# Second attention of a four-layer block: the product with the values per single key tile, in four column tiles (two heads by two query halves)

**Profile.** How to read it: one execution, slowest core, us unless ns; L and a number is a source line. 1 busy time by engine, 2 the same in 40 slices (tenths; PEclk the granted TensorE clock), 3 DMA queues, 4 the chain that set the end, 5 groups by cost and what they waited for, 6 DMA issues and landing times. The chain is left out here.

```text
span 1658.2 us, 24969 instructions
## 1 busy us (share of the span) xinstructions
PE 1500.6 (90%) x9349; PEld 565.8 (34%) x9349; DVE 1271.3 (77%) x1743; ACT 1049.6 (63%) x1868; POOL 75.4 (5%) x134
## 2 busy tenths in 40 slices
PE   7999995998677899999999999999999999999866
PEld 3678685444444322222222222222222222222124
DVE  5665656446799899989899988988989989887035
ACT  2321120223666288888888888887888878878851
POOL 0000003001212200000000000000000000000000
PEclk9999998999999699999999999999999999999986
DMA  7624100011000000000000000000000000000000
GB/s 250 241 80 159 80 0 15 27 34 47 20 19 10 8 12 1 1 1 1 1 1 1 1 1 1 1 1 1 1 1 1 1 1 2 1 1 1 0 1 13
DMA packets 31711, 43.06 MB, mean 26 GB/s; under 512 B 4469, under 2 KB 27834, under 8 KB 30714
## 3 DMA queue, kind: packets, MB, share of 16 engines
q1 hardware_dynamic: 31610, 41.69, 7.5%
HBM read 41.16 MB, written 0.52 MB: 25 GB/s over the span
## 5 line engine op out<-in xcount | busy, mean ns | idle before, releaser
L1581 ACT ACTIVATE x_probs<-banks 128x512 f32<-128x512 f32 (+1 forms) x1632 | 847.4, 602 | 165.3 <-PE banks L1518 164.7
L1609 DVE TENSOR_REDUCE x_cmax<-banks 128x2 f32<-128x986 f32 x728 | 831.9, 1182 | 95.2 <-PE banks L1505 70.8
L1518 PE MATMUL banks<-x_qs,kT 64*128 64x512 bf16 (+1 forms) x1632 | 486.6, 384 | 42.1 <-ACT x_probs L1581 23.7
L1533 PE MATMUL banks<-x_probs,v_nat 128*9 128x512 f32 (+1 forms) x3264 | 439.8, 601 | 0.2 <-ACT x_probs L1581 0.2
L1505 PE MATMUL banks<-kT,x_qs 64*128 64x493 bf16 x1456 | 374.2, 376 | 1.3 <-DVE x_cmax L1609 1.3
L1518 PEld LDWEIGHTS banks<-x_qs,kT 64*128 64x128 bf16 (+1 forms) x1632 | 121.3, 93 | 587.2 <-ACT x_probs L1581 539.8
L1214 DVE TENSOR_REDUCE cmax<-banks 128x512 f32 (+2 forms) x208 | 130.6, 667 | 14.5 <-PE banks L1058 12.6
L496 ACT ACTIVATE a_pr<-a_ms,a_nmax 128x6404 f32<-128x6404 f32 x8 | 45.1, 5641 | 148.4 <-DVE a_nmax L393 148.4
L326 PE MATMUL banks<-a_pT,a_ctx 128*128 128x128 f32 (+1 forms) x816 | 109.7, 278 | 4.7 <-DVE a_pT L420 4.7
L420 DVE COPY a_pT<-banks 128x512 f32<-128x512 f32 (+1 forms) x104 | 69.0, 670 | 57.7 <-PE banks L305 57.7
L1505 PEld LDWEIGHTS banks<-kT,x_qs 64*128 64x128 bf16 x1456 | 80.5, 94 | 88.8 <-DVE x_cmax L1609 73.8
(11 more groups left out here) (235 smaller groups left out, 903.3 us busy)
## 6 DMA issues: line engine op xcount, KB each, us to landing
a_ms<-in_fside_1xSxS_dram SPq DMA_DIRECT2D x6, 3202.0 KB, 10.3
a_ms<-in_fside_1xSxS_dram SPq DMA_DIRECT2D x10, 512.0 KB, 5.3
a_chunk<-in_ctx_dram SPq DMA_DIRECT2D x12, 256.0 KB, 4.8
p_chunk<-in_ctx_dram SPq DMA_DIRECT2D x12, 256.0 KB, 2.8
a_ms<-in_fside_1xSxS_dram SPq DMA_DIRECT2D x1, 1154.0 KB, 7.4
m_w<-in_L_ffn_w_gate_dram SPq DMA_DIRECT2D x16, 64.0 KB, 1.8
m_w<-in_L_ffn_w_up_dram SPq DMA_DIRECT2D x16, 64.0 KB, 1.9
m_w<-in_L_ffn_w_down_dram SPq DMA_DIRECT2D x16, 64.0 KB, 1.9
```

What stands on the lines that cost most here:

```text
L1518: pe.matmul(ps[SCB + tile % SB][0:rows, :], kT[64 * i:64 * i + 64, pair_of(w), kt * P:kt * P + rows], qs[64 * i:64 * i + 64, w % 2, 0, :], ...
L1533: mm = pe.matmul(ps[ACC][c:c + VW, :], vn[0:rows, kt, 2 * pair_of(w) + i, :], probs[0:rows, (first + 2 * kk + i) % PB, :], start=(k == 0), ...
L1581: nc.scalar.activation(probs[0:rows, tile % PB, :], ps[SCB + tile % SB][0:rows, :], ACT.Exp).then_inc(probs_ready, 1)
L1609: nc.vector.tensor_reduce(cmax[:, v % 2, :, t, j], big[:, bank:bank + 2, 0:PN], AX_X, ALU.max).then_inc(slot_free, 1)
```

**Timings so far.**

- median of three runs: 1656.43 us (1656.4 to 1659.78)
- the profiled execution's own time: 1659.95 us
- its span in the profile: 1658.2 us
- mean granted TensorE clock: 0.964 of full
- busy: TensorE matmul / weight load: 1500.6 / 565.8 us
- busy: VectorE / ScalarE / GpSimd: 1271.3 / 1049.6 / 75.4 us
- exponentials, ScalarE, 128x512, 1632: 847.4 us busy, 165.3 us idle before them
- reductions of the pieces, VectorE, 728: 831.9 us busy, 95.2 us idle before them
- products with the values, TensorE, 3264 records: 439.8 us busy
- first and last product with the values start at: 584.5 and 1596.0 us

**Computes.**

```python
qh = (q @ Wq.T + bq).reshape(B, Nq, 16, 8).transpose(0, 2, 1, 3)
kh = (k @ Wk.T + bk).reshape(B, Nkv, 16, 8).transpose(0, 2, 1, 3)
vh = (v @ Wv.T + bv).reshape(B, Nkv, 16, 8).transpose(0, 2, 1, 3)
attn = softmax(einsum('bhqd,bhkd->bhqk', qh, kh) * 8 ** -0.5, axis=-1)
out = einsum('bhqk,bhkd->bhqd', attn, vh)
out = out.transpose(0, 2, 1, 3).reshape(B, Nq, 128) @ Wo.T + bo
```

**Change tried.**

`weigh` takes one key tile at a time. The four column tiles now are two heads by two halves of the unit's 512 queries, 256 columns each, so the bank holds final sums in its first 256 columns: the copy by ScalarE has half the columns, the transposes are two in place of four, and VectorE copies the transposed result where it had added partial sums. VectorE takes the reciprocal of the totals two steps later, and the scaling by it is done by GpSimd. Products stand in nearly every step, not in every second one; after the start of a unit two steps take two key tiles each.

```diff
--- before.py
+++ after.py
@@ -1355,6 +1355,7 @@
     MAXB, SCB, ACC = 0, 4, 7
     VW = HD + 1
     LAG = 2
+    HB = BANK // 2
     TURN_AFTER = 5
     OUT_AT = 5
     LAST_TURN = STEPS - KT - 3
@@ -1373,7 +1374,7 @@
         tleft = sb("x_tleft", [P, ROWS_U])
         top0 = sb("x_top0", [P, ROWS])
         tleft0 = sb("x_tleft0", [P, ROWS])
-        oT = sb("x_oT", [P, BANK])
+        oT = sb("x_oT", [P, HB])
         osum = sb("x_osum", [P, ROWS_U, VW])
         rtotal = sb("x_rtotal", [P, ROWS_U])
         ps, big = g["ps"], g["big"]
@@ -1384,7 +1385,8 @@
         slot_full, slot_free = sem("x_slot_full"), sem("x_slot_free")
         unit_maxed = sem("x_unit_maxed")
         scores_ready, probs_ready, pv_done = sem("x_scores"), sem("x_probs_ready"), sem("x_pv")
-        oT_kept, bo_added = sem("x_oT_kept"), sem("x_bo_added")
+        oT_kept, total_inverted, o_done, bo_added = (
+            sem("x_oT_kept"), sem("x_total_inverted"), sem("x_o_done"), sem("x_bo_added"))
         dve_step, pool_step = sem("x_dve_step"), sem("x_pool_step")
 
         block = ctx.enter_context(nc.Block())
@@ -1429,20 +1431,22 @@
             return READY + TOTAL + v - READY + sum(output_at(s) is not None for s in range(LAST_TURN)) + 1
 
         def uses_by_output(w):
+            if w == UNITS - 1:
+                return 2 * UNITS + TOTAL
             step = (w + 1) * KT + OUT_AT
             n = pieces_by(step)
             turns = READY + sum(turned_after(q) is not None for q in range(n)) + (step >= LAST_TURN)
             return n + turns + w + 1
 
         def weighed_at(step):
+
             w, kt = step // KT, step % KT
-            if kt < LAG and w > 0:
-                return w - 1, KT // 2 - 1 + kt
-            if kt == LAG + 2:
-                return w, 0
-            if kt > LAG + 2 and (kt - LAG) % 2:
-                return w, (kt - LAG - 1) // 2
-            return None
+            if kt < LAG:
+                return [(w - 1, KT - LAG + kt)] if w > 0 else []
+            if kt in (LAG + 2, LAG + 3):
+                first = 2 * (kt - LAG - 2)
+                return [(w, first), (w, first + 1)]
+            return [(w, kt - LAG)] if kt > LAG + 3 else []
 
         @block.sync
         def _(sp):
@@ -1451,7 +1455,19 @@
         @block.gpsimd
         def _(pool):
             link = Link(pool, pool_step)
+
+            def divide_output(w):
+                pool.wait_ge(total_inverted, w + 1)
+                qh, head = half_of(w), 2 * pair_of(w)
+                nc.gpsimd.tensor_tensor(
+                    on[:, qh * QT:(qh + 1) * QT, head:head + 2, :],
+                    osum[:, :, 0:HD].rearrange("p (t i) d -> p t i d", i=2),
+                    rtotal[:, :].rearrange("p (t i) -> p t i", i=2).unsqueeze(3).to_broadcast([P, QT, 2, HD]),
+                    ALU.mult).then_inc(o_done, 1)
+
             for v in range(READY, UNITS):
+                if v > READY:
+                    divide_output(v - READY - 1)
                 pool.wait_ge(unit_maxed, v - READY + 1)
 
                 def rows_of(part):
@@ -1466,6 +1482,8 @@
                 link(nc.gpsimd.tensor_copy(rows_of(1), by_head(tleft)))
                 nc.gpsimd.tensor_tensor(rows_of(2), by_head(tleft), rows_of(1), ALU.subtract).then_inc(max_split, 1)
 
+            for w in range(UNITS - READY - 1, UNITS):
+                divide_output(w)
             pool.wait_ge(g["last"].loaded, 16 * g["last"].LOADS)
             nc.gpsimd.tensor_tensor(g["x"][:, :, :], g["x"][:, :, :],
                                     g["last"].bo[:, :, :].to_broadcast([P, ST, D]), ALU.add).then_inc(bo_added, 1)
@@ -1519,27 +1537,26 @@
                           kT[64 * i:64 * i + 64, pair_of(w), kt * P:kt * P + rows],
                           qs[64 * i:64 * i + 64, w % 2, 0, :], start=True, stop=True).then_inc(scores_ready, 1)
 
-            def weigh(w, k):
-
-                kts = [kt for kt in (2 * k, 2 * k + 1) if kt < KT]
-                first = 2 * (w * KT + kts[0])
-                pe.wait_ge(probs_ready, first + 2 * len(kts))
-                if k == 0 and w > 0:
+            def weigh(w, kt):
+
+                first = 2 * (w * KT + kt)
+                rows = tile_rows(kt)
+                pe.wait_ge(probs_ready, first + 2)
+                if kt == 0 and w > 0:
                     pe.wait_ge(oT_kept, w)
-                for kk, kt in enumerate(kts):
-                    rows = tile_rows(kt)
-                    for i in range(2):
-                        c = 32 * (2 * kk + i)
-                        mm = pe.matmul(ps[ACC][c:c + VW, :], vn[0:rows, kt, 2 * pair_of(w) + i, :],
-                                       probs[0:rows, (first + 2 * kk + i) % PB, :],
-                                       start=(k == 0), stop=(kt == KT - 1 - kk), skip_group_check=True)
-                mm.then_inc(pv_done, 2 * len(kts))
+                for i in range(2):
+                    for half in range(2):
+                        c = 32 * (2 * half + i)
+                        mm = pe.matmul(ps[ACC][c:c + VW, 0:HB], vn[0:rows, kt, 2 * pair_of(w) + i, :],
+                                       probs[0:rows, (first + i) % PB, half * HB:(half + 1) * HB],
+                                       start=(kt == 0), stop=(kt == KT - 1), skip_group_check=True)
+                mm.then_inc(pv_done, 2)
 
             def turn_output(w):
                 pe.wait_ge(oT_kept, w + 1)
                 bank = take_slot()
-                for t in range(QT):
-                    mm = pe.transpose(ps[bank][:, t * P:(t + 1) * P], oT[:, t * P:(t + 1) * P], ident[:, :])
+                for j in range(HB // P):
+                    mm = pe.transpose(ps[bank][:, j * P:(j + 1) * P], oT[:, j * P:(j + 1) * P], ident[:, :])
                 mm.then_inc(slot_full, 1)
 
             turn(0)
@@ -1556,10 +1573,10 @@
                 score(step, 1)
                 if output_at(step) is not None:
                     turn_output(output_at(step))
-                if weighed_at(step) is not None:
-                    weigh(*weighed_at(step))
-            for k in range((KT - LAG) // 2, KT // 2 + 1):
-                weigh(UNITS - 1, k)
+                for w, kt in weighed_at(step):
+                    weigh(w, kt)
+            for kt in range(KT - LAG, KT):
+                weigh(UNITS - 1, kt)
             turn_output(UNITS - 1)
 
         @block.scalar
@@ -1568,7 +1585,7 @@
                 act.wait_ge(pv_done, 2 * KT * (w + 1))
                 if w > 0:
                     act.wait_ge(slot_full, uses_by_output(w - 1))
-                nc.scalar.activation(oT[:, :], ps[ACC][:, :], ACT.Copy).then_inc(oT_kept, 1)
+                nc.scalar.activation(oT[:, :], ps[ACC][:, 0:HB], ACT.Copy).then_inc(oT_kept, 1)
 
             for step in range(STEPS):
                 w, kt = step // KT, step % KT
@@ -1576,8 +1593,8 @@
                 for i in range(2):
                     tile = 2 * step + i
                     act.wait_ge(scores_ready, tile + 1)
-                    if kt % 2 == 0 and i == 0:
-                        wait(act, pv_done, tile + (4 if kt < KT - 1 else 2) - PB)
+                    if i == 0:
+                        wait(act, pv_done, tile + 2 - PB)
                     nc.scalar.activation(probs[0:rows, tile % PB, :], ps[SCB + tile % SB][0:rows, :], ACT.Exp
                                          ).then_inc(probs_ready, 1)
                 if kt == LAG and w > 0:
@@ -1617,20 +1634,17 @@
                                         AX_X, ALU.max).then_inc(unit_maxed, 1)
 
             def output(w):
-                link.sync()
+
+                wait(dve, o_done, w)
                 bank = next_slot()
-                nc.vector.tensor_reduce(
-                    osum[:, :, :].rearrange("p (t i) d -> p t i d", i=2),
-                    ps[bank][:, :].rearrange("p (t k i d) -> p t i d k", t=QT, k=2, i=2)[:, :, :, 0:VW, :],
-                    AX_X, ALU.add).then_inc(slot_free, 1)
-                dve.wait_ge(slot_free, uses[0])
-                link(nc.vector.reciprocal(rtotal[:, :], osum[:, :, HD]))
-                qh, head = half_of(w), 2 * pair_of(w)
-                link.add(nc.vector.tensor_tensor(
-                    on[:, qh * QT:(qh + 1) * QT, head:head + 2, :],
-                    osum[:, :, 0:HD].rearrange("p (t i) d -> p t i d", i=2),
-                    rtotal[:, :].rearrange("p (t i) -> p t i", i=2).unsqueeze(3).to_broadcast([P, QT, 2, HD]),
-                    ALU.mult))
+                nc.vector.tensor_copy(
+                    osum[:, :, :].rearrange("p (f j i) d -> p f j i d", f=2, j=2),
+                    ps[bank][:, 0:HB].rearrange("p (j f i d) -> p f j i d", j=2, f=2, i=2)[:, :, :, :, 0:VW]
+                ).then_inc(slot_free, 1)
+
+            def invert_total(w):
+                dve.wait_ge(slot_free, uses_by_output(w))
+                nc.vector.reciprocal(rtotal[:, :], osum[:, :, HD]).then_inc(total_inverted, 1)
 
```

(3 more changed lines are left out.)

**Estimate beforehand.** Two almost equal loops were taken to bound the second attention: ScalarE with TensorE (2.37 us) and VectorE (2.36 us). Savings of 57, 9 and 5 us, about 70 in all, gave 1587 us, range 1570 to 1625.

**Effect.** Faster: a run takes 5.9% less time than it did.

The kernel took 1560.12 us (median of four runs; 1557.81 to 1562.99) against 1658.11 us before (median of four; 1656.4 to 1661.15): a ratio of 0.9408, 95% interval 0.9383 to 0.9433. The profiled execution took 1558.58 us, with a span of 1556.8 us.

A forecast was written before the change was run, and what follows sets the result against it.

The forecast's parts named there:

- 0.55 us for the shorter product: Second attention, TensorE: about 0.43 us of streaming plus 0.12 to set up, giving about 1.1 us a step with a piece.
- The feared 0.75 us a product: Strongest way to slower: doubled loads make TensorE need 1.3 us a step, kernel about 1730 us; chance of slower 0.08.
- VectorE's 95 us of idle time: Second attention, mostly steps without a piece and unit ends: two slots bridge it, so 57 us go.
- the unit ends: VectorE's wait of 1.96 us at unit ends: some 2 us expected to stay at each.
- The last 58 steps: Steps without pieces in the second attention: fall from 1.185 to 1.03 us each, 9 us less.
- the scaling and its waits: VectorE's work in the second attention: loses the scaling (0.22) and waits, about 0.35 us a unit, 5 us.
- VectorE alone would set the pace: Steps with pieces after the change: TensorE needs about 1.1 us a step, under VectorE's 1.18.
- VectorE takes 2.36 us for two pieces (2 x 1182 ns): Second attention before the change: VectorE's loop for two pieces, almost equal to the 2.37 us of ScalarE and TensorE.
- two loops of almost equal length: Second attention before: ScalarE and TensorE take 2.37 us for two steps, VectorE 2.36 us for two pieces; both bound it.
- the 71 us of my sum: Whole kernel: 57 us of VectorE's idle time, 9 of the last steps, 5 of VectorE's work; given as about 70 us.

**Why the prediction was right in its direction and too small in its size.**

The main cause of the outcome: before the change a product of two key tiles held TensorE for 0.98 us in every second step, longer than the three score banks could bridge, so that ScalarE idled 0.31 us and two steps took 2.37 us whatever VectorE did; a product of 0.55 us in every step removes this, and a step with a piece takes about 1.09 us. The sum at such a place in the kernel before, with the exponentials that follow:

```profile
1547.09 2.06 ACT L1581 ACTIVATE x_probs<-banks 128x512 f32<-128x512 f32 x4 [0.30 <-PE banks L1518]
```

The first of four exponentials, begun at 1544.72 and 0.60 us long, gave its bank back at 1545.32. From there ScalarE had work until 1546.78, for 1.46 us. TensorE began the next score 0.06 us later and the product 0.31 us behind that; the product held it for 0.98 us, and 0.42 us after the start of the following score ScalarE could go on. That makes 1.77 us, 0.31 too many. With a product of 0.55 us the same sum gives an estimated 1.34 us, and nothing is missing.

With the products put back in pairs, and everything else of the change left in, the kernel took 1643.1 us, against 1560.1 with the whole change and 1658.1 without it. With the old form of the product merely cut in halves over two steps, and nothing else changed, it took 1585.3 us, against 1659.9 us for the kernel before in the same comparison.

The mechanism of the gain was forecast. Point by point, the forecast first and what came behind it:

- *TensorE would need 0.55 us for the shorter product and about 1.1 us a step.* Right: 0.55 and 1.08 us. The feared 0.75 us a product, from twice the number of loads, did not come.
- *Of VectorE's 95 us of idle time 57 us would go, from steps without a piece and unit ends.* 95.2 became 38.0 us, but that the number fits is in part luck. 24.4 of the 95.2 us have no releaser in the profile; they are short waits within the pairs of pieces (shown below), which the forecast did not know of. Some 9 us more came from a clock that fell and is not part of the forecast; the 1.96 us on which it rested for the unit ends is one such place. With the products put back in pairs and the clock at full, the idle time was 83.9 us.
- *The last 58 steps would fall to 1.03 us each, 9 us.* A little small: 0.98 us each, because I took half of the 2.06 us that four exponentials span. The records overlap, and nine in a row span 4.53 us. Up to the start of the last layer the stretch lost 8.7 us, with 2.1 us given back at the end to GpSimd's bias addition, which now waits behind the last scaling, and with one fall of the clock (1442.0 to 1445.4 us) that the kernel before did not have there.
- *VectorE would lose the scaling and its waits, 5 us.* Near: in the steps with pieces its time beside the reductions and the idle time before them fell from 20.8 to 13.6 us. With the scaling alone put back on VectorE this was 17.3 us, the steps with pieces took 3.5 us more, and the whole kernel the same (1559.8 us), as the end became 2.1 us shorter.
- *With pieces, VectorE alone would set the pace, above TensorE.* Not so: with a fifth less for it to reduce, the kernel after took 1553.9 us, a gain not clear of noise, and its step stayed at 1.08 us. TensorE is as slow.

The step that failed was the size of one term: "VectorE takes 2.36 us for two pieces (2 x 1182 ns)", and the sentence built on it, that two loops of almost equal length bound the kernel. 1182 ns is how long one record lasts. Where VectorE does not wait, reductions start 1.09 us apart; records of 1.18 us then overlap. The kernel before, two neighbouring pairs, each row taken from a timeline cut to the one reduction:

```profile
1002.78 1.19 DVE L1609 TENSOR_REDUCE x_cmax<-banks 128x2 f32<-128x986 f32 x1
1003.88 1.18 DVE L1609 TENSOR_REDUCE x_cmax<-banks 128x2 f32<-128x986 f32 x1
1005.15 1.19 DVE L1609 TENSOR_REDUCE x_cmax<-banks 128x2 f32<-128x986 f32 x1
```

A longer window shows the same reductions as one run:

```profile
999.14 13.03 DVE L1609 TENSOR_REDUCE x_cmax<-banks 128x2 f32<-128x986 f32 x11
```

The starts lie 1.10 and 1.27 us apart in turn, 2.37 in all: before every second reduction VectorE waited about 0.18 us. Half of that is idle time in which no record is open (1003.88 + 1.18 to 1005.15, 0.09 us), which the timeline draws into the run and the page books without a releaser (95.2 - 70.8 = 24.4 us); the other half is hidden, because the record before was still open. That hidden half is why the busy time of the same 728 reductions could fall from 831.9 to 804.9 us. I held it fixed: 27 us, the difference between the 71 us of my sum (57, 9 and 5 us) and the 98 us measured. So two pieces cost VectorE 2.18 us and not 2.36, and only the other loop, of 2.37 us, bound these steps of the kernel before. The chip says the same without this arithmetic: with a fifth less to reduce, the kernel before took 1654.3 us, two steps stayed at 2.37 us, and 151 us of work turned into 141 us of idle time.

The Trainium skill, Perfetto Trace Analysis, Optimizing Scalar/DVE Operations, says that the profiled latency of an instruction holds more than the time the engine is taken, since the acknowledgement of the write overlaps the next instruction. The traces agree that records are longer than the time the engine is taken: 1.18 against 1.09 us on VectorE, and 0.60 against (4.53 - 0.60) / 8 = 0.49 us on ScalarE; what the overlapping part does they do not show. The Trainium skill, VectorE: DVE Perf Modes, The DRAIN you can't avoid, has the next operation start only when the pipeline is empty, and names a kind that starts earlier. The traces do not tell which holds here, and show only that the records overlap.

Some of the difference is not the change's own. The second attention began 3.3 us earlier in the profiled execution after, and the last layer took 2.0 us longer; both stretches are outside what was changed. And TensorE's granted clock fell in the kernel before to the lower of its two levels, 1.2 GHz, six times for 3.4 us among the steps with pieces, each at the start of a unit's products. The windows view of such a place, with one at full clock ahead of it (columns: stretch, its length, busy time and count of PE, PEld, DVE, ACT and POOL, granted clock, DMA share, GB/s):

```profile
897.00:901.00 4.00, 3.62 (x25) 1.05 (x28) 3.53 (x4) 3.70 (x8) 0.00 (x0) 1.00 0.00 0
1025.00:1029.00 4.00, 3.79 (x17) 0.82 (x17) 2.04 (x3) 2.42 (x6) 0.00 (x0) 0.57 0.00 0
```

```profile
900.27 1.19 DVE L1609 TENSOR_REDUCE x_cmax<-banks 128x2 f32<-128x986 f32 x1 [0.47 <-PE banks L1505]
...
1028.62 1.19 DVE L1609 TENSOR_REDUCE x_cmax<-banks 128x2 f32<-128x986 f32 x1 [1.96 <-PE banks L1505]
```

At full clock VectorE idled 0.47 us there, at half clock 1.96 us, and 1.74 to 1.80 us at the other places: some 1.4 us each time, 8 to 9 us in six. In the kernel after it did not happen among these steps, nor in the kernel with the products back in pairs, so that it does not follow from the longer product. The profiles sort by another part of the change. All three with the old product of two key tiles, and with it the full copy by ScalarE and four transposes, have such falls among these steps: six before, four with the product cut in halves, two with a fifth less to reduce. None of the four with the new form, its half copy and two transposes, has one there (the first 6 us of the attention aside, where every kernel is at half clock). That the lighter output path avoids them is suggested by this and not shown: each kernel was profiled once, and chance has a part, since among 13 runs of the kernel before the mean granted clock lay between 0.961 and 0.971, with 1663.7 us at the lowest and 1653 us at the highest. If it does avoid them, that is more than half of the 15 us that the rest of the change is worth, and VectorE's shorter work beside the reductions (20.8 us before, 14.3 us with the products back in pairs) is most of what is left.

**What to carry to other kernels.**

An in-order engine that feeds another through a few buffers should not carry out long blocks at long intervals: compare the longest block with what the buffers hold (here 0.98 us against three banks of 0.49 us each, less 0.79 us for the one score that still fits in and the way there and back), not the sums of work. The mean length of a record is not an engine's rate. (Length of a run - length of one) / (count - 1) gives the mean distance between starts, and that is the rate only if the engine never waited in the run: here one run gave 1.09 us, and another without a marked gap 1.185 us, as the mean of 1.10 and 1.27. So take the shortest distance that recurs; an engine that seems busy without a gap may still be waiting. When several loops lie within a few per cent, take work from the supposed bound and see whether the period moves before you sum up.

**What the runs showed of the hardware beyond that.**

Eight weight loads and eight matmuls with 256 columns in four column tiles (float32, as the profile counts them) hold TensorE for 0.55 us (952.24 to 952.79 in the kernel after). Sixteen of each with 256 columns took 0.97 us (1001.59 to 1002.56, products back in pairs), eight with 512 columns 0.98 (1545.69 to 1546.67, before). Doubling the number of loads and products at the same streamed columns cost nothing that can be seen; each block that is set apart costs an estimated 0.12 us besides its columns (2 x 0.55 against 0.98).
